# Attention scores of two heads side by side in plain fp32, on a ring of five PSUM banks

## The chip, the cores and the metric

The kernel runs on all 8 cores of one Trainium2 chip. Each core computes two of the sixteen batches and nothing is exchanged between them. The time is in device microseconds (us), that of the slowest core. Every core has TensorE (PE, with its weight loads as PEld), VectorE (DVE), ScalarE (ACT), GpSimd (POOL) and SyncE (SP), which here only issues DMAs. PSUM has eight banks of 512 fp32 columns on 128 partitions.

## The reference, cut to what matters

```python
x = x + 0.5 * ffn(layernorm(x), Wr, Wi, Wo)      # 8 experts, the best 2 of each token
x = x + attn(layernorm(x), W_qkv, W_o)
x = x + 0.5 * ffn(layernorm(x), Wr, Wi, Wo)

def attn(x, W_qkv, W_o):                         # x (16, 512, 128), 16 heads of 64
    Q, K, V = per head: x @ W_qkv.T
    first 32 of the 64 dims of Q and K: qk * cos + rotate_half(qk) * sin
    scores = Q @ K.T, causal mask, / 8
    out = softmax(scores) @ V
    return concat(out) @ W_o.T                   # all of it in fp32
```

## The kernel before, in words

A core holds its two batches of 512 tokens and walks through 16 pairs of heads (8 of each batch). Each engine has its own program; the order on each is written out by hand, and semaphores tie them together. `body` loops over the pairs `p`. The tables `EXTRAS`, `VECTOR` and `ROUTE_EXP` hang the other work (value projections V, experts Y1 and Y2, output projection O, transposes T of the normed tokens, router logits L, layer norms S and A, ranking G and gates P of the router) into named places of the pairs: `mid`, `post`, `end`, `late` on all engines, `a` to `f` on VectorE.

For one head `scores` makes four score tiles of 128 queries against 128, 256, 384 and 512 keys, in three units: tile 3 (512 keys), tiles 2 and 0 (384 and 128), tile 1 (256). Q and K are held as a high part in fp32r and a remainder, laid so that one matmul of 128 rows covers K's high and low part at once; each tile takes two matmuls, with `Q_hi` (L515) and `Q_lo` (L517), over one head. Only the first pair is computed otherwise: plain fp32 on the 64 rows of its head (L512), one head after the other. The trace shows a plain fp32 matmul as two records. For the parts ScalarE writes `K_hi` (L803) and both `Q_hi` (L811), GpSimd subtracts `K_lo` (L1325) and both `Q_lo` (L1335, L1341), and six DMAs on SP's queue move halves between the row groups (`place`, L1506 to L1514).

`maxima` (L1139) adds the causal mask, writes the masked scores to SBUF and takes the row maximum; `exps` (L767) takes the exponential and the row sum; `turn_probs` (L534) transposes a head's ten 128x128 blocks on TensorE; `copy_pt` (L779) brings them to `probsT`, three copies a head; `weigh_values` (L556) multiplies with V, both heads of a pair into the two 64-column halves of the array, also plain fp32. `invert`, `spread_den` (L567) and `copy_r` make the divisor, `normalise` (L1163) writes `OT`, and `out_project` (L587) follows for every second pair. `project` (L476, L477, L480) makes the Q and K of the pair two ahead, and `rotate` (L1088, L1089), `swap_halves` (L1098) and `sum_rotated` (L1313) turn them.

PSUM banks 0, 1, 2 are those of the score units, with part of the transposed blocks; banks 5 and 6 hold the rest of the transposed blocks; banks 3 and 4 are a ring of two for everything shared (V, Y, O, T, L, R, Q, K); bank 7 holds the weighted values. On TensorE a pair goes: scores of head 2p units 0 and 1, the ten transposes of the head before, unit 2, `mid`, projection, `weigh_values` of the pair before, `spread_den`, `post`, scores of head 2p+1 units 0 and 1, the transposes of head 2p, unit 2, `end`, `late`.

Of the kernel before, what the change touches and what calls it, by code (L numbers as in the profile page):

```python
# [29 lines left out]
SCORE_AT = {3: (0, 0), 2: (1, 512), 0: (1, 896), 1: (2, 1024)}  # L30
SCORE_UNITS = [[3], [2, 0], [1]]


PROBT_AT = {2: (0, 0), 0: (1, 256), 1: (2, 768), 3: (2, 1152)}
PROBT_UNITS = [[2], [0], [1, 3]]
PROBT_WIDTH = [256, 512, 512]
PROB_COLS = 1280

# [50 lines left out]
    (0, 'c'): [('S1', 1), ('A1', 1)],  # L89
# [37 lines left out]
def whole_order():  # L127
    order = list(PROLOGUE)
    for b in range(B):
        for p in range(NPAIR):  # L130
            started = not b == p == 0
            sh, pn = after(p, 2)
            qk = [("Q", b + sh, pn), ("K", b + sh, pn)] if b + sh < B else []

            def slot(name):
                return [(k, b + x, i) for k, x, i in extras(p, name, b == 0, b == B - 1)]

            sh, pp = before(p)
            order += slot("mid") + (qk + [("R", b + sh, pp)] if started else []) + slot("post") + slot("end")
            order += (qk if not started else []) + slot("late")  # L140
    return order + [("R", B - 1, NPAIR - 1)] + [(k, B - 1, i) for k, _, i in EPILOGUE]
# [16 lines left out]
def reader_of(unit):  # L158
    kind, b, p = unit
    if kind in ("Q", "K") and (b, p) == (0, 1):  # L160
        return "act"
    return READER.get(kind, "dve")
# [24 lines left out]
def build(nc, x, w_qkv, w_o, w_r, w_i, w_out, cos_q, sin_q, cos_k, sin_k, ident_d, rank_d, mask_d, out):  # L187
    outer = ExitStack()
    with outer:
# [23 lines left out]
        with ExitStack() as st:  # L213
# [3 lines left out]
            def asem(name):  # L217
                return sem(name, st)
# [41 lines left out]
            rot = asb("rot", [P, 2, 4, S])  # L260

            Q_hi = asb("Q_hi", [P, 2, 2, S], F32R)
            Q_lo = asb("Q_lo", [P, 2, 2, S], F32R)
            K_hi = asb("K_hi", [P, S], F32R)
            K_lo = asb("K_lo", [P, S], F32R)
            K_both = asb("K_both", [P, 2, 2, S], F32R)
            probs = asb("probs", [P, 2, PROB_COLS])
            probsT = asb("probsT", [P, 2, PROB_COLS])
# [9 lines left out]
            spare = probsT[:, :, :].rearrange("p a c -> p (a c)")  # L278
# [36 lines left out]
            first_raw, raw_ready, halved, padded, rotated, turned_half, qk_sum = (  # L315
                asem(n) for n in ("first_raw", "raw_ready", "halved", "padded", "rotated", "turned_half", "qk_sum"))
            qk_high, low_done, qk_done, k_hi_moved, k_lo_moved, q_moved = (
                asem(n) for n in ("qk_high", "low_done", "qk_done", "k_hi_moved", "k_lo_moved", "q_moved"))
# [8 lines left out]
            PROBT_COL = [3 * BANK - PROBT_WIDTH[0], 5 * BANK, 6 * BANK]  # L327


            first_q, first_k = OT[:, NPAIR - 2, :], OT[:, NPAIR - 1, :]  # L330

            raw = {"Q": R[:, :], "K": inv_wide[:, :, :].rearrange("p i d -> p (i d)")}
# [20 lines left out]
            def moved(pair):  # L353
                return pair * 2 * 16


            def turn_of(k, n):
                return 1 + (n == 0 if k == 1 else n == 2)


            def head_no(b, shift, h):
                return (b + shift) * H + h
# [11 lines left out]
            with nc.Block() as block:  # L374

                @block.tensor
                def _(pe):
# [14 lines left out]
                    def keep_warm(o, n):  # L392

                        for _ in range(n):
                            pe.matmul(o, Q_lo[:, 0, 0, 0:P], Q_lo[:, 0, 1, :], start=True, stop=True)  # L395
# [87 lines left out]
                    def scores(b, h, units, start=False):  # L483


                        r, a, k = (h // 2) % 2, h % 2, head_no(b, 0, h)
                        pair = pair_no(b, 0, h // 2)
                        if pair == 0:

                            pe.wait_ge(qk_sum, 2)  # L490
                        elif a == 0 and units[0] == 0:

                            pe.wait_ge(qk_done, pair)

                            pe.wait_ge(q_moved, moved(pair))

                            pe.wait_ge(k_hi_moved, moved(pair))

                            pe.wait_ge(k_lo_moved, moved(pair))
                        for u in units:  # L500
                            if not start:

                                pe.wait_ge(max_done, k * 3 - 2 + u)
                                if u == 2:

                                    pe.wait_ge(pt_copied, k * 3 - 2)

                            for i in SCORE_UNITS[u]:
                                at, n, q = SCORE_AT[i][1], (i + 1) * P, slice(i * P, (i + 1) * P)
                                first_of_unit = i == SCORE_UNITS[u][0]  # L510
                                if pair == 0:
                                    mm = pe.matmul(flat[:, at:at + n], first_q[OWN[a], q], first_k[OWN[a], 0:n],  # L512
                                                   start=first_of_unit, stop=(i == SCORE_UNITS[u][-1]), skip_group_check=True)
                                    continue
# [1062 lines left out]
```

## Time and profile before

| | |
|---|---|
| three runs | 277.23 us median (273.13 to 284.08) |
| the profiled execution | 274.89 us |
| its span on the slowest core, first to last instruction | 271.6 us (the eight cores: 267.8 to 271.6) |
| TensorE | 240.7 us busy (89%) |
| VectorE | 204.8 us (75%) |
| ScalarE | 184.8 us (68%) |
| GpSimd | 152.1 us (56%) |
| DMA | 17.5 MB moved, of which 4.89 MB read from and 0.52 MB written to HBM |

The execution's time is 3.3 us more than the span, for what lies around the first and the last instruction. Busy times of one engine count overlapping instructions once. A matmul is drawn with its way through the array, so the next one starts before it ends: the distance between two starts is what a matmul costs a full engine.

### The profile page before, as it was taken

The numbers are of one execution on the slowest core, as the hardware profiler recorded it, in microseconds if no ns is written. First come the engines' busy times: TensorE is split into PE (matmuls) and PEld (weight loads), VectorE is DVE, ScalarE is ACT, GpSimd is POOL, SyncE is SP. The second block draws the span as 40 slices with busy tenths as digits, with TensorE's granted clock in tenths as the row PEclk, the third lists the DMA queues.
The fourth block names the chain that finished last, engine by engine and source line by source line (L and its number), as shares of the span: only waits on it lengthen the run. The fifth ranks groups of instructions, "written<-read, shape, count | busy, mean of one in ns | idle before, by whom it ended". The sixth has DMA issues, their size and how long they took to land.

```text
span 271.6 us, 4703 instructions; the slowest of 8 cores (267.8 to 271.6 us)
## 1 busy us (share of the span) xinstructions
PE 240.7 (89%) x1405; PEld 185.2 (68%) x1405; DVE 204.8 (75%) x681; ACT 184.8 (68%) x503; POOL 152.1 (56%) x143
## 2 busy tenths in 40 slices
PE   6995859989997999987999999697999969999980
PEld 4784525666875696955878697576879747877860
DVE  2597463789899696999877589878888993661696
ACT  1256117458967676787898887789897959872733
POOL 5035896534375849986656547344653744504474
PEclk9999775699998999999999999889999988999996
DMA  5990001303150403231413404031514313100011
GB/s 119 308 291 3 0 2 40 77 0 82 39 116 3 95 21 70 51 87 31 116 43 76 100 18 116 4 92 26 117 23 97 77 43 80 36 4 0 0 32 45
DMA packets 11528, 17.51 MB, mean 64 GB/s; under 512 B 2032, under 2 KB 4336, under 8 KB 11376
## 3 DMA queue, kind: packets, MB, share of 16 engines
q1 hardware_dynamic: 10944, 17.02, 25.3%
q10 hardware_dynamic: 560, 0.20, 0.3%
q8 instruction: 11, 0.18, 0.3%
q14 instruction: 13, 0.11, 0.1%
HBM read 4.89 MB, written 0.52 MB: 20 GB/s over the span
## 4 chain that ended last, share of the span: by engine, by line
PE 48%; DVE 13%; ACT 8%; issue 3%; DVEq 0%
PE banks L556 10%; PE banks L534 10%; PE banks L587 5%; PE banks L517 5%; ACT probs L767 5%; PE banks L515 4%; ACT probsT L779 3%; PE banks L567 3%; PE banks L476 2%; PE banks L395 2%; PE banks L480 2%; PE banks L477 2%; DVE X L1062 2%; DVE probs L1139 1%; PE banks L388 1%
## 5 line engine op out<-in xcount | busy, mean ns | idle before, releaser
L1139 DVE CUSTOM_DVE_ANT_0 probs<-banks,causal 128x512 f32<-128x512 f32 (+3 forms) x128 | 57.2, 488 | 31.4 <-PE banks L517 24.8
L767 ACT ACTIVATE probs<-probs,negmax 128x512 f32<-128x512 f32 (+3 forms) x128 | 70.6, 557 | 14.2 <-DVE negmax L1139 14.0
L779 ACT ACTIVATE probsT<-banks 128x512 f32<-128x512 f32 (+1 forms) x96 | 47.0, 522 | 26.4 <-PE banks L534 25.8
L1313 POOL TENSOR_TENSOR rot<-rot 128x512 f32<-128x512 f32 x30 | 38.6, 1286 | 40.1 <-DVE rot L1098 38.9
L534 PE MATMUL banks<-ident,probs 128*128 128x128 f32 x320 | 45.3, 293 | 4.3 <-ACT probs L767 4.3
L515 PE MATMUL banks<-K_both,Q_hi 128*128 128x512 f32 (+1 forms) x120 | 42.1, 351 | 2.6 <-DVE negmax L1139 2.3
L534 PEld LDWEIGHTS banks<-ident,probs 128*128 128x128 f32 x320 | 37.9, 150 | 5.4 <-ACT probs L767 5.0
L556 PE MATMUL banks<-probsT,V 128*64 128x512 f32 (+3 forms) x256 | 38.1, 440 | 0.0
L517 PE MATMUL banks<-K_both,Q_lo 128*128 128x512 f32 (+1 forms) x120 | 36.3, 327 | 0.0
L556 PEld LDWEIGHTS banks<-probsT,V 128*64 128x64 f32 x256 | 17.0, 137 | 22.6 <-issue 19.9
L1325 POOL TENSOR_TENSOR K_lo<-rot,K_hi 128x512 fp32r<-128x512 f32 x15 | 19.3, 1284 | 23.4 <-issue 21.5
L515 PEld LDWEIGHTS banks<-K_both,Q_hi 128*128 128x128 f32 x120 | 23.0, 192 | 6.7 <-issue 3.0
L767 ACT ACTIVATION_READ_ACCUMULATOR probs<-probs,negmax 128x1 f32 x128 | 24.7, 193 | 0.0
L517 PEld LDWEIGHTS banks<-K_both,Q_lo 128*128 128x128 f32 x120 | 23.3, 194 | 1.6
L395 PE MATMUL banks<-Q_lo 128*128 128x512 f32 x69 | 20.9, 456 | 2.8 <-POOL Q_lo L1412 2.6
L1335 POOL TENSOR_TENSOR Q_lo<-rot,Q_hi 64x512 fp32r<-64x512 f32 x15 | 19.1, 1275 | 7.3 <-ACT Q_hi L811 6.9
L1098 DVE STREAM_SHUFFLE rot<-rot 128x512 f32<-128x512 f32 x30 | 20.9, 739 | 0.0
L1341 POOL TENSOR_TENSOR Q_lo<-rot,Q_hi 64x512 fp32r<-64x512 f32 x15 | 19.4, 1295 | 2.2
L1088 DVE TENSOR_TENSOR rot<-banks,tables 128x512 f32<-128x512 f32 x28 | 19.1, 681 | 0.3 <-PE banks L480 0.3
L395 PEld LDWEIGHTS banks<-Q_lo 128*128 128x128 f32 x69 | 14.7, 221 | 6.4 <-POOL Q_lo L1412 2.6
L1089 DVE TENSOR_TENSOR rot<-banks,tables 128x512 f32<-128x512 f32 x28 | 19.0, 679 | 0.0
L811 ACT ACTIVATE Q_hi<-rot 64x512 fp32r<-64x512 f32 x30 | 18.7, 624 | 0.4
(116 smaller groups left out, 458.0 us busy)
## 6 DMA issues: line engine op xcount, KB each, us to landing
K_both<-K_hi SPq DMA_DIRECT2D x30, 128.0 KB, 2.3
K_both<-K_lo SPq DMA_DIRECT2D x30, 128.0 KB, 2.3
Q_hi<-Q_hi SPq DMA_DIRECT2D x30, 128.0 KB, 2.3
wn<-in_L_attn_W_qkv_dram SPq DMA_DIRECT2D x1, 1024.0 KB, 8.7
probsT<-in_L_ffn_Wi_dram SPq DMA_DIRECT2D x2, 256.0 KB, 4.4
probsT<-in_L_ffn_Wo_dram SPq DMA_DIRECT2D x2, 256.0 KB, 6.9
wn<-in_L_attn_W_qkv_dram SPq DMA_DIRECT2D x1, 512.0 KB, 11.2
WoT<-in_L_attn_W_o_dram SPq DMA_DIRECT2D x1, 512.0 KB, 11.5
```

What stands on the lines that cost most here:

```text
L395: pe.matmul(o, Q_lo[:, 0, 0, 0:P], Q_lo[:, 0, 1, :], start=True, stop=True)
L515: pe.matmul(flat[:, at:at + n], Q_hi[:, r, a, q], K_both[:, r, a, 0:n], start=first_of_unit, stop=False, skip_group_check=True)
L517: mm = pe.matmul(flat[:, at:at + n], Q_lo[:, r, a, q], K_both[:, r, a, 0:n], start=False, stop=(i == SCORE_UNITS[u][-1]), skip_group_check ...
L534: mm = pe.transpose(flat[:, col:col + P], probs[:, h % 2, at:at + P], ident[:, :])
L556: mm = pe.matmul(banks[a * DK:(a + 1) * DK, O_BANK, j * P:S], V[:, j, hd * DK:(hd + 1) * DK], probsT[:, a, at:at + S - j * P], start=(n == ...
L767: ex = act.activation(probs[:, h % 2, cols], probs[:, h % 2, cols], ACT.Exp, scale=-1.0, bias=negmax[:, h % 2, i:i + 1], accum_out=den[:, ...
L779: act.activation(probsT[:, h % 2, at:at + n], flat[:, PROBT_COL[u]:PROBT_COL[u] + n], ACT.Copy).then_inc(pt_copied, 1)
L1098: dve.stream_shuffle(rot[:, r, n + 1, :], rot[:, r, n + 1, :], mask=swap).then_inc(turned_half, 1)
L1139: mx = dve.tensor_tensor_reduce(probs[:, h % 2, cols], flat[:, cols], causal[:, S - (i + 1) * P:S], -1.0, 3e38, ALU.add, ALU.min, negmax[: ...
L1313: pool.tensor_tensor(rot[:, r, n, :], rot[:, r, n, :], rot[:, r, n + 1, :], ALU.add).then_inc(qk_sum, 1)
L1325: pool.tensor_tensor(K_lo[:, :], rot[:, r, 2, :], K_hi[:, :].bitcast(F32), ALU.subtract).then_inc(low_done, 1)
L1341: pool.tensor_tensor(Q_lo[OWN[1], r, 1, :], rot[OWN[1], r, 0, :], Q_hi[OWN[1], r, 1, :].bitcast(F32), ALU.subtract).then_inc(qk_done, 1)
```

## The change

- `scores` does both heads of a pair at once, in plain fp32: head 0 on rows 0 to 63, head 1 on rows 64 to 127, alternating, each into a bank of its own. No fp32r parts, no moves: `high_k`, `high_q`, `low_k`, `low_q` and SP's `place` are gone.
- Every unit of a head takes the next bank of a ring of five (0, 1, 2, 5, 6). Its transposed blocks go back into the same bank over the scores. `copy_pt` copies them by tile (four copies a head), and `probsT` is laid out by key block.
- A pair goes on TensorE: unit 0 of both heads, transposes of unit 2 of the pair before, Q, `mid`, unit 1, K, `weigh_values`, transposes of unit 0, `spread_den`, unit 2, `post`, transposes of unit 1 of head 0, `end`, those of head 1, `late`.
- VectorE's `rotate` makes the cosine product and shuffles Q or K straight from PSUM; the sine product is made on GpSimd in `sum_rotated`, ahead of the sum. `rot` has three slots in place of two. The table's sign is turned over.
- The norm apply `A1` moves from place `c` to `e` of pair 0, and `own "e"` ahead of `invert`.
- The matmuls that keep the clock up (`keep_warm`) read a `zeros` tile.

```diff
-SCORE_UNITS = [[3], [2, 0], [1]]
-PROBT_UNITS = [[2], [0], [1, 3]]
-PROBT_WIDTH = [256, 512, 512]
+UNITS = [[3], [2, 0], [1]]
+SCORE_AT = {3: 0, 2: 0, 0: 3 * P, 1: 0}
+UNIT_BANKS = [0, 1, 2, 5, 6]
...
-    (0, 'c'): [('S1', 1), ('A1', 1)],
+    (0, 'c'): [('S1', 1)],
+    (0, 'e'): [('A1', 1)],
...
+                    def scores(b, p, u):
+                        pair, r = pair_no(b, 0, p), pair_no(b, 0, p) % 3
+                        if u == 0:
+                            pe.wait_ge(qk_sum, 2 * pair + 2)
+                        taken_before = unit_no(pair, u, 1) - len(UNIT_BANKS)
+                        if taken_before >= 0:
+                            pe.wait_ge(pt_copied, taken_before + 1)
+                        for i in UNITS[u]:
+                            at, n, q = SCORE_AT[i], (i + 1) * P, slice(i * P, (i + 1) * P)
+                            for a in range(2):
+                                mm = pe.matmul(unit_bank(pair, u, a)[:, at:at + n], rot[OWN[a], r, 0, q], rot[OWN[a], r, 2, 0:n],
+                                               start=(i == UNITS[u][0]), stop=(i == UNITS[u][-1]), skip_group_check=True)
+                                if i == UNITS[u][-1]:
+                                    mm.then_inc(scores_ready, 1)
...
+                            scores(b, p, 0)
                             if started:
+                                turn_probs(b, sh, pp, 2)
+                                if more:
+                                    project(b, nsh, pn, ("Q",))
                             run(extras(p, "mid", first, last), b)
+                            scores(b, p, 1)
                             if started:
                                 if more:
-                                    project(b, nsh, pn)
+                                    project(b, nsh, pn, ("K",))
                                 weigh_values(b, sh, pp, first and p == 1)
+                            turn_probs(b, 0, p, 0)
+                            if started:
                                 spread_den(b, sh, pp)
+                            scores(b, p, 2)
                             run(extras(p, "post", first, last), b)
-                            scores(b, h + 1, (0, 1))
-                            turn_probs(b, 0, h, not started)
-                            scores(b, h + 1, (2,))
+                            turn_probs(b, 0, p, 1, (0,))
                             run(extras(p, "end", first, last), b)
+                            turn_probs(b, 0, p, 1, (1,))
...
+                                copy_pt(b, sh, pp, 2)
+                            exps(b, p, 0)
+                            route_exps(b, p, "mid", first, last)
                             run(extras(p, "mid", first, last), b, first)
+                            exps(b, p, 1)
+                            copy_pt(b, 0, p, 0)
                             if started:
                                 copy_r(b, sh, pp, first and p == 1)
                             run(extras(p, "post", first, last), b, first)
+                            exps(b, p, 2)
+                            copy_pt(b, 0, p, 1, (0,))
                             run(extras(p, "end", first, last), b, first)
+                            copy_pt(b, 0, p, 1, (1,))
...
-                        dve.tensor_tensor(rot[:, r, n + 1, :], o, tables[:, n + 1, :], ALU.mult).then_inc(rotated, 1)
-                        dve.tensor_tensor(rot[:, r, n, :], o, tables[:, n, :], ALU.mult).then_inc(shared_read_dve, 1)
+                        dve.tensor_tensor(rot[:, r, n, :], o, tables[:, n, :], ALU.mult)
+                        dve.stream_shuffle(rot[:, r, n + 1, :], o, mask=swap).then_inc(shared_read_dve, 1)
...
+                            maxima(b, p, 0)
                             own(b, p, "a", first, last)
+                            if not started:
+                                rotate(0, 0, 1, 0)
+                            elif more:
+                                rotate(b, nsh, pn, 0)
                             run(extras(p, "mid", first, last), b)
                             own(b, p, "b", first, last)
+                            maxima(b, p, 1)
+                            if started and more:
+                                rotate(b, nsh, pn, 2)
                             own(b, p, "c", first, last)
                             own(b, p, "d", first, last)
+                            maxima(b, p, 2)
+                            run(extras(p, "post", first, last), b)
                             if started:
                                 normalise(b, sh, pp, first)
                             run(extras(p, "end", first, last), b)
+                            own(b, p, "e", first, last)
+                            invert(b, 0, p)
...
+                        pool.tensor_tensor(rot[:, r, n + 1, :], rot[:, r, n + 1, :], tables[:, n + 1, :], ALU.mult
+                                           ).then_inc(sin_done, 1)
...
-                        pool.memset(Q_lo[:, :, :, :].bitcast(F32), 0.0).then_inc(padded, 1)
+                        pool.memset(zeros[:, :].bitcast(F32), 0.0).then_inc(padded, 1)
```

## Rows read from the trace of the kernel before

**Rows 1.** The page, busy time, share of the span and instructions of each engine.
```profile
PE 240.7 (89%) x1405; PEld 185.2 (68%) x1405; DVE 204.8 (75%) x681; ACT 184.8 (68%) x503; POOL 152.1 (56%) x143
```

**Rows 2.** Busy time by stretch, slowest core; PEclk is the granted clock.
```profile
38.10:58.80 20.70, 19.54 (x54) 11.84 (x55) 13.01 (x45) 10.80 (x27) 11.32 (x10) 0.67 0.17 39
58.80:242.87 184.07, 171.87 (x1122) 135.34 (x1120) 150.72 (x496) 148.38 (x402) 106.90 (x92) 0.97 0.26 61
242.87:272.00 29.13, 21.25 (x117) 16.72 (x117) 17.27 (x60) 12.40 (x44) 14.29 (x19) 0.91 0.06 18
```

**Rows 3.** Timeline of TensorE, one head: start, length, then the instruction.
```profile
131.47 0.48 PE L515 MATMUL banks<-K_both,Q_hi 128*128 128x512 f32 x1
...
132.55 1.28 PE L534 MATMUL banks<-ident,probs 128*128 128x128 f32 x10
133.58 0.36 PE L515 MATMUL banks<-K_both,Q_hi 128*128 128x256 f32 x1
...
133.91 1.95 PE L587 MATMUL banks<-WoT,OT 128*128 128x128 f32 x16
```

**Rows 4.** The same, where the first pair's scores end.
```profile
38.16 4.60 PE L512 MATMUL banks<-OT 64*128 64x512 f32 x8 [3.05 <-DVE OT L1125]
42.70 0.79 PE L388 MATMUL banks<-W_hi,xT_hi 128*128 128x512 f32 x1
...
45.55 3.78 PE L512 MATMUL banks<-OT 64*128 64x512 f32 x6
49.26 2.39 PE L534 MATMUL banks<-ident,probs 128*128 128x128 f32 x10
51.59 0.70 PE L512 MATMUL banks<-OT 64*128 64x256 f32 x2
52.22 0.50 PE L388 MATMUL banks<-W_hi,xT_hi 128*128 128x512 f32 x1
```

**Rows 5.** The same, around the weighted values of a pair.
```profile
128.20 0.39 PE L477 MATMUL banks<-xT_hi,W_lo 128*128 128x512 f32 x1
128.43 0.40 PE L480 MATMUL banks<-xT_lo,W_hi 128*128 128x512 f32 x1
128.75 2.37 PE L556 MATMUL banks<-probsT,V 128*64 128x512 f32 x16
131.06 0.66 PE L567 MATMUL banks<-ident,inv_wide 128*128 128x128 f32 x4
```

**Rows 6.** Timeline of TensorE, its waits: in brackets idle time and releaser.
```profile
123.02 0.49 PE L408 MATMUL banks<-ident,xn 128*128 128x128 f32 x2 [1.64 <-DVE xn L956]
...
173.20 0.66 PE L408 MATMUL banks<-ident,xn 128*128 128x128 f32 x4 [2.29 <-ACT V L755]
...
222.72 2.40 PE L534 MATMUL banks<-ident,probs 128*128 128x128 f32 x10 [1.21 <-ACT probs L767]
```

**Rows 7.** Groups by line: busy us, mean ns; then idle before and releaser.
```profile
L1139 DVE CUSTOM_DVE_ANT_0 probs<-banks,causal 128x512 f32<-128x512 f32 (+3 forms) x128 | 57.2, 488 | 31.4 <-PE banks L517 24.8 <-PE banks L512 6.3
L767 ACT ACTIVATE probs<-probs,negmax 128x512 f32<-128x512 f32 (+3 forms) x128 | 70.6, 557 | 14.2 <-DVE negmax L1139 14.0
L779 ACT ACTIVATE probsT<-banks 128x512 f32<-128x512 f32 (+1 forms) x96 | 47.0, 522 | 26.4 <-PE banks L534 25.8
L1313 POOL TENSOR_TENSOR rot<-rot 128x512 f32<-128x512 f32 x30 | 38.6, 1286 | 40.1 <-DVE rot L1098 38.9
L1098 DVE STREAM_SHUFFLE rot<-rot 128x512 f32<-128x512 f32 x30 | 20.9, 739 | 0.0
L1088 DVE TENSOR_TENSOR rot<-banks,tables 128x512 f32<-128x512 f32 x28 | 19.1, 681 | 0.3 <-PE banks L480 0.3
L811 ACT ACTIVATE Q_hi<-rot 64x512 fp32r<-64x512 f32 x30 | 18.7, 624 | 0.4
```

**Rows 8.** Timeline of VectorE: gates P1 and the maximum behind them.
```profile
78.42 0.19 DVE L1006 TENSOR_REDUCE total<-expo 128x4 f32<-128x32 f32 x1
...
81.42 0.69 DVE L1139 CUSTOM_DVE_ANT_0 probs<-banks,causal 128x512 f32<-128x512 f32 x1
```

More of the change, by code:

```diff
@@ L158, in reader_of @@
 def reader_of(unit):
[L159 to L162, printed above, removed]
+    return READER.get(unit[0], "dve")
 class Banks:
@@ L481, in project @@
                                       ).then_inc(shared_ready, 1)
[L483 to L514, printed above, removed]
-                                pe.matmul(flat[:, at:at + n], Q_hi[:, r, a, q], K_both[:, r, a, 0:n],
-                                          start=first_of_unit, stop=False, skip_group_check=True)
-                                mm = pe.matmul(flat[:, at:at + n], Q_lo[:, r, a, q], K_both[:, r, a, 0:n],
-                                               start=False, stop=(i == SCORE_UNITS[u][-1]), skip_group_check=True)
-                            mm.then_inc(scores_ready, 1)
@@ new lines, in copy_pt @@
+                    def copy_pt(b, sh, p, u, heads=(0, 1)):
+                        pair = pair_no(b, sh, p)
+                        for a in heads:
+                            act.wait_ge(pt_ready, unit_no(pair, u, a) + 1)
+                            for i in UNITS[u]:
+                                of = unit_bank(pair, u, a)[:, SCORE_AT[i]:SCORE_AT[i] + (i + 1) * P]
+                                cp = act.activation(probsT[:, a, 0:i + 1, i * P:(i + 1) * P],
+                                                    of.rearrange("p (j c) -> p j c", c=P), ACT.Copy)
+                            cp.then_inc(pt_copied, 1)
@@ L1458, in body @@
-                            for slot in ("post", "end", "late"):
-                                run(extras(p, slot, first, last), b, last and p == NPAIR - 1 and slot == "late")
+                            roots(b, p, "a", first, last)
+                            if not started:
+                                sum_rotated(0, 0, 1, 0)
+                            elif more:
+                                sum_rotated(b, nsh, pn, 0)
+                            run(extras(p, "mid", first, last), b)
@@ new lines, in body @@
+                            roots(b, p, "b", first, last)
+                            if started and more:
+                                sum_rotated(b, nsh, pn, 2)
+                            roots(b, p, "cd", first, last)
+                            for slot in ("post", "end"):
+                                run(extras(p, slot, first, last), b)
+                            if not started:
+                                sum_rotated(b, nsh, pn, 0)
+                                sum_rotated(b, nsh, pn, 2)
@@ L1460, in body @@
+                            run(extras(p, "late", first, last), b, last and p == NPAIR - 1)
                             roots(b, p, "ef", first, last)
```

294 lines of the change are left out of this document (80 added, 214 removed).

## The prediction

> **What bounds the kernel now.** I read the page's busy times first [rows 1]. TensorE is busy for 89% of the span; no other engine reaches 80%. An average over stages with different limits says little, so the stretches come next [rows 2]. From 58.8 us, where the second pair's scores begin, to 242.87 us, where the last pair's are done, TensorE is busy for 171.87 of 184.07 us: 93%, idle for 12.2 us. There VectorE and ScalarE have 33 and 36 us to spare. A change in this stretch moves the end by what it does to TensorE's own work, or to those 12.2 us; work taken off the others is worth only what it takes out of them. The granted clock is 0.97 here. As it is either 1.2 or 2.4 GHz, 6% of the stretch (11 us) ran at the lower one, which cost 5.5 us at most. The stretch ahead of it, 38.1 to 58.8 us, is the first pair's: busy as well, but at 0.67.
>
> Then I read what the 12.2 us wait for [rows 6]. The long ones are few: transposes of normed tokens (1.64 us for the norm on VectorE, 2.29 us for a shared bank that ScalarE had yet to read), and the places behind the router's gates. Gates hold VectorE from 78.42 to 81.42 us, 3.0 us, ahead of a maximum [rows 8]; then the exponentials are late, then the transposes (behind the second such gates, 1.21 us before the one at 222.72). That one also takes 2.40 us for ten blocks where 1.28 is usual [rows 3, 6]: the clock had fallen.
>
> **TensorE: the scores.** Units 0 and 1 of a head cost 132.55 - 131.47 = 1.08 us, unit 2 133.91 - 133.58 = 0.33 us: 1.41 us a head, 2.82 us a pair, changes of kind of matmul included [rows 3]. Ten transposes cost 1.03 us, so 0.103 each; their number stays.
>
> The new form is not shown as such, but its two halves are. Plain fp32 on 64 rows is what L512 does, one head after the other: 42.70 - 38.16 = 4.54 us a head at the lower clock, so 2.27 us at the full one [rows 4]. Plain fp32 with both heads at once, in the two column halves, is what L556 does: 131.06 - 128.75 = 2.31 us for the same 1280 columns of both heads [rows 5]. So the two halves run side by side there, and I take it that the two row halves do so too. What is the share of fixed cost? Unit 2 alone, 256 columns, took 52.22 - 51.59 = 0.63 us at what reads like the full clock [rows 4]. With 2.31 for 1280 columns that gives 1.64 ns a column and 0.21 us for each block of such matmuls, until the next kind runs. Entering one costs 0.09 us: L480's matmul has 0.32 us to itself where the one before it had 0.23 [rows 5]. The new scores of a pair are three blocks: 1280 x 1.64 ns = 2.10, plus 3 x 0.30, plus 0.09 since Q now follows transposes: 3.09 us against 2.82. Over the 15 pairs behind the first: **+4.0 us**. Bounds: 2.8 a pair if half of the switches hide behind weight loads (0), 3.5 if loads of 128 weight columns for two tiles get in the way (+10), and 5.0 if the heads don't overlap (+33, a rival below).
>
> The trace shows 0.2 us lost wherever a block on half of the array ends [rows 4, 5]. The Trainium skill, TensorEngine Tiling (Array Packing), section Key Properties, says that changing the tiling mode drains TensorE; the rows agree, and it speaks against cutting one tiled block a pair into four. The Trainium skill, TensorE: Matmul & The Clock Gate, section LDWEIGHTS, puts a weight load at its columns / 1.2 ns: an estimate from it is 107 ns for the 128 columns here where L556 loads 64, which for a block's first loads would make some 0.1 us more, +4.5 us in all; no row here has two such loads side by side.
>
> **The other engines.** ScalarE loses `high_k` and `high_q`, three instructions a pair (L811 624 ns each [rows 7]), and gains two small copies a pair, near 0.2 us each by the part of a copy that doesn't depend on width. VectorE loses one product of 0.68 us for each of Q and K, and the shuffle of 0.74 us now reads PSUM [rows 7]; I leave its time. GpSimd loses three subtractions a pair and gains two products, at 1.29 us an operation [rows 7]. SP loses six DMAs a pair. None of them is the bound, so by themselves these are worth 0; they matter in the waits.
>
> **The waits, by a walk along a pair.** Time 0 is the start of unit 0. TensorE: unit 0 to 1.1, four transposes to 1.5, Q to 2.3, unit 1 to 3.5, K to 4.2, weighted values to 6.6 (2.4 with entry), eight transposes to 7.4, denominators to 7.8, unit 2 to 8.5, eight transposes to 9.3; then what `mid` to `late` add. VectorE: a maximum is 57.2 / 128 = 0.45 us, so unit 0 to 2.2, Q's two instructions 1.3 to 3.8 (they wait for Q), unit 1 (four) to 5.5, K's two behind it. ScalarE: an exponential is 70.6 / 128 = 0.55 us [rows 7]; those of unit 1 end near 6.8, and only then, by its order, can it copy the blocks of unit 0, two copies of 0.55. Unit 2's scores claim the bank that the first of these copies frees, near 7.7. They fit with 0.1 us to spare. Unit 0 of the next pair claims the bank of unit 1's first head: the copy stands behind the exponentials of unit 2 (until 10.1) and ends near 10.7. TensorE is there at 9.3 plus extra work. Most pairs have 1.4 us or more of it, pair 2 of the last batch has none (wait 1.5), pair 5 little (0.7).
>
> Into this walk VectorE's extra tasks go, all at `a` or `b`, ahead of the maxima of unit 1. The gates (3.0 us [rows 8]) move these to 8, the exponentials to 9, the copy to 9.7: unit 2 waits some 2.6 us, twice. The norm at `a` and `b` of pair 1 does the same for 1.8 us, and the V copy behind unit 2 costs 0.5 more. The transposes of pair 5 still wait for their norm, about 2.2. With 0.15 us in the other pairs: 5.2 + 2.3 + 2.2 + 1.5 + 0.7 + 1.3 = 13.2 us in place of 12.2: **+1 us**. Of the 12.2, the old waits at the bank of V shrink (2.29 to 0.5), but new ones of the same length come at the ring. I leave the clock's 5.5 us as they are.
>
> **The first pair.** Its scores fall from two times 4.54 us at the lower clock to about half, as both heads go at once. But here it isn't TensorE's work that counts. V(0, 1) now claims a bank that VectorE's `rotate` frees only after both maxima of unit 0, and unit 2 waits for `copy_pt` behind the exponentials of unit 1. Walked with the clock at 1.2 GHz, the pair takes 20 to 21 us as before (20.7 [rows 2]), with six more transposes done in it: **0**, between -3 and +2. TensorE sat idle for 3.05 us ahead of it, for VectorE's last sum [rows 4]; GpSimd no longer makes products beside that sum, from which I take between 0 and 1 us: **-0.6**. The tail: ten transposes behind the warming matmuls become four, six are done before them; 0.
>
> **Sum.** 4.0 + 1.0 - 0.6 = +4.4 us. Span 271.6 + 4.4 = 276.0, and with the 3.3 us around it 279.3 against the profiled execution's 274.89; I say 279. That execution lies 0.8% below the median of the three runs (277.23), so the same change on the median would read 281.6. A measurement of this kernel can tell about 2% from no change: 269.4 to 280.4 counts as within.
>
> **Rivals.**
> 1. *The relief wins* (faster). For it: 39 us of VectorE's and GpSimd's exchange on L1313 and 26 us of L779's waiting are chains of small hand-overs [rows 7] that the new order shortens, and my walk uses the old durations, measured beside a busy GpSimd. If the 12.2 us fall to 5, the clock then costs 3 in place of 5.5, and the blocks are near 2.82: -7.2 - 2.5 - 0.6 = -10, time 265.
> 2. *The ring closes in every pair* (slower). The walk leaves 0.1 us between the copy of unit 0 and unit 2's claim. It decides as soon as unit 1's exponentials end after 6.9 us: ScalarE's order holds the copy behind them. 0.6 to 0.7 us late in 14 pairs are +9 on top of my sum: 288.
> 3. *The heads don't overlap on rows* (slower). L512 ran one head at a time, so no row shows two row halves at work, only column halves. Price: 2.1 us in 15 pairs, +32: 311. Against it: each head has its own bank and its own rows. The Trainium skill, TensorEngine Tiling, section Restrictions and Gotchas, says that different row tiles can't access one PSUM bank at the same time; the ring gives neighbouring numbers to the heads, so this does not bite.
>
> **Chances.** Forecast 0.50 (range 272 to 288), relief 0.26, ring 0.12, no overlap 0.12. The likeliest is the forecast's own, 279. The range 263 to 292 leaves out the missing overlap and the edges of the others, 2 in 10. Within 2%: 0.30 of the forecast, 0.03 of the relief, 0.02 of the ring: 0.35. Faster: 0.23 + 0.01 = 0.24. Slower: 0.19 + 0.12 + 0.10 = 0.41.
>
> **What would show it.** Score matmuls of both heads starting in pairs, a pair's three blocks 3.1 us from start to start of the next kind; idle before unit 2's scores of 2 to 3 us in the pairs with gates, released by the copy to `probsT`; TensorE still over 90% busy between the second pair and the last; the second pair's scores starting near 58 us. The prediction is wrong if the blocks cost under 2.6 or over 3.6 us, or if the idle time in that stretch is under 8 or over 18 us.

## The result

The changed kernel takes 277.52 us (median of 4 runs, 277.11 to 278.04). The kernel before, on the same chip, takes 275.40 (median of 4, 273.13 to 284.08). Some executions of any kernel fall into a slower state, and every ratio and interval in this document is of the fast ones alone; here these are 273.13 and 273.57 us of the kernel before and all four of the changed one. The ratio is 1.0154, with a 95% interval of 1.0121 to 1.0186: slower by about 4 us, more than the scatter and less than the 2% taken as no change. The profiled execution took 278.04 us, where 279 was forecast, with a span of 275.9 us, where 276.0 was forecast. The overhead around the span was 2.1 us this time and not 3.3.

The page first, then the stretches cut at the same events as in [rows 1, 2]: first scores, second pair's scores, warming matmuls of the tail.

```profile
PE 244.9 (89%) x1405; PEld 163.9 (59%) x1405; DVE 186.5 (68%) x625; ACT 159.1 (58%) x488; POOL 125.7 (46%) x124
```

```profile
36.12:58.17 22.05, 18.38 (x61) 11.43 (x61) 11.99 (x45) 9.72 (x27) 8.49 (x7) 0.61 0.00 0
58.17:247.73 189.56, 177.95 (x1122) 115.25 (x1122) 134.50 (x442) 126.24 (x392) 86.50 (x77) 0.98 0.00 1
247.73:276.00 28.27, 20.57 (x112) 15.96 (x111) 17.07 (x59) 11.21 (x40) 14.28 (x19) 0.93 0.07 19
```

Every engine but TensorE is relieved: VectorE by 18 us, ScalarE by 26, GpSimd by 26. TensorE is the one that gained work, and it is the bound. Between the second pair and the last it is busy for 177.95 us where it was 171.87 (+6.1), and idle for 11.6 where it was 12.2 (-0.6): +5.5. The first pair starts 2.0 us earlier and lasts 1.4 us longer, so the second begins 0.6 us earlier. The tail, to the end of the span, takes 28.2 us where it took 28.7.

Where the 6.1 us come from is read off TensorE's timeline, in a pair with gates. Take differences of starts, as the lengths shown are modelled.

```profile
70.94 1.13 PE L487 MATMUL banks<-rot 64*128 64x512 f32 x4
72.00 0.66 PE L501 MATMUL banks<-ident,probs 128*128 128x128 f32 x4
72.41 0.47 PE L466 MATMUL banks<-xT_hi,W_hi 128*128 128x512 f32 x1
...
73.28 1.14 PE L487 MATMUL banks<-rot 64*128 64x384 f32 x8
74.35 0.50 PE L466 MATMUL banks<-xT_hi,W_hi 128*128 128x512 f32 x1
...
75.25 2.38 PE L518 MATMUL banks<-probsT,V 128*64 128x512 f32 x16
77.55 1.09 PE L501 MATMUL banks<-ident,probs 128*128 128x128 f32 x8
78.48 0.60 PE L529 MATMUL banks<-ident,inv_wide 128*128 128x128 f32 x4
81.42 0.70 PE L487 MATMUL banks<-rot 64*128 64x256 f32 x4 [2.34 <-ACT probsT L741]
82.06 1.09 PE L501 MATMUL banks<-ident,probs 128*128 128x128 f32 x8
82.90 0.48 PE L378 MATMUL banks<-M_hi,xT_hi 128*128 128x512 f32 x1
```

The blocks take 1.06, 1.07 and 0.64 us: 2.77, plus three entries of 0.09 and the one of Q (0.08), 3.12 a pair where the forecast had 3.09 and the kernel before 2.82 [rows 3]. Unit 0 does 2 x 512 columns in 1.06 us, so the two row halves run side by side. The twenty transposes of a pair now stand in three groups, 0.41, 0.93 and 0.84 us: 2.18, where two times ten took 2.06 [rows 3]. The eight behind the weighting, which works on 64-column tiles, take 0.09 us more than the eight behind a score block. Over 15 pairs the blocks make +4.5 and the transposes +1.8, together 6.3 against 6.1 measured. The 6.1 also holds what the clock changed (0.97 before, 0.98 now), which this sum leaves out.

The long waits of the same engine, in the same view, but for the first of 2.34 us at 81.42, which the rows above show:

```profile
120.39 0.70 PE L487 MATMUL banks<-rot 64*128 64x256 f32 x4 [0.43 <-ACT probsT L741]
...
122.91 1.01 PE L398 MATMUL banks<-ident,xn 128*128 128x128 f32 x4 [0.79 <-DVE xn L882]
...
172.59 0.74 PE L487 MATMUL banks<-rot 64*128 64x256 f32 x4 [3.44 <-ACT probsT L741]
...
188.70 1.13 PE L487 MATMUL banks<-rot 64*128 64x512 f32 x4 [1.25 <-ACT probsT L741]
...
223.06 0.70 PE L487 MATMUL banks<-rot 64*128 64x256 f32 x4 [2.34 <-ACT probsT L741]
```

The table of waits sums them: `probsT` releases scores 8 times, for 11.9 us in all (1.55 of them in the first pair). The waits of [rows 6] for a shared bank and for late exponentials are gone; the ring has taken their place at nearly the same sum.

One core's profile hides how regular this is. Medians over the eight cores, from the same three events in each core's timeline:

| kernel | first pair, us | second to last pair, us |
|---|---|---|
| before | 20.7 | 182.7 |
| before, late tasks | 20.7 | 180.8 |
| changed | 20.8 | 189.2 |
| changed, late tasks | 20.4 | 182.9 |
| the same, V bank earlier | 18.2 | 184.3 (182.6 to 184.5) |
| the same, copy earlier too | 17.3 | 179.1 |

The profiled core of before was one of its slower ones (184.07 against 182.7): on the medians the main stretch grew by 6.5 us and not by 5.5. All eight cores of before are idle for 12 us of it, but four run it at a granted clock of 0.99 (181.1 to 182.0 us) and four at 0.97 (183.5 to 184.0); the changed kernel's eight are all at 0.98, so a part of the 6.5 us is the clock's.

### The profile page after: what moved, and what is told of

Read it like the earlier page. It is cut to its first block, busy times and chain, and to the rows that moved or that the text cites. A ratio compares the mean times of both kernels' runs of the same rounds, so it can differ in the third digit from the quotient of the medians.

```text
span 275.9 us, 4431 instructions; the slowest of 8 cores (272.6 to 275.9 us)
## 1 busy us (share of the span) xinstructions
PE 244.9 (89%) x1405; PEld 163.9 (59%) x1405; DVE 186.5 (68%) x625; ACT 159.1 (58%) x488; POOL 125.7 (46%) x124
## 4 chain that ended last, share of the span: by engine, by line
PE 63%; DVE 15%; ACT 9%; POOL 5%; issue 5%; DMA 2%; SPq 0%; DVEq 0%; POOLq 0%; ACTq 0%
PE banks L487 14%; PE banks L501 12%; PE banks L518 10%; ACT probs L729 5%; PE banks L549 5%; PE banks L378 4%; PE banks L380 3%; PE banks L379 3%; DVE probs L1053 3%; PE banks L466 2%; POOL W_lo L1287 2%; ACT probsT L741 2%; DMA probsT<-in_L_ffn_Wo_dram 2%; PE banks L385 2%; DVE rot L1013 2%
## 5 line engine op out<-in xcount | busy, mean ns | idle before, releaser
L729 ACT ACTIVATE probs<-probs,negmax 128x512 f32<-128x512 f32 (+3 forms) x128 | 70.5, 553 | 41.9 <-DVE negmax L1053 41.9
L1218 POOL TENSOR_TENSOR rot<-rot,tables 128x512 f32<-128x512 f32 x30 | 38.3, 1278 | 76.8 <-DVE rot L1013 76.0
L741 ACT ACTIVATE probsT<-banks 128x512 f32<-128x512 f32 (+3 forms) x128 | 47.3, 431 | 31.1 <-PE banks L501 31.0
L487 PE MATMUL banks<-rot 64*128 64x512 f32 (+3 forms) x256 | 50.2, 491 | 14.0 <-ACT probsT L741 11.9
L487 PEld LDWEIGHTS banks<-rot 64*128 64x128 f32 x256 | 21.6, 193 | 31.9 <-ACT probsT L741 18.3
L1012 DVE TENSOR_TENSOR rot<-banks,tables 128x512 f32<-128x512 f32 x30 | 20.6, 686 | 3.0 <-PE banks L470 3.0
L385 PE MATMUL banks<-zeros 128*128 128x512 f32 x69 | 21.0, 456 | 1.3 <-POOL zeros L1292 1.3
L1013 DVE STREAM_SHUFFLE rot<-banks 128x512 f32<-128x512 f32 x30 | 22.0, 734 | 0.0
L466 PE MATMUL banks<-xT_hi,W_hi 128*128 128x512 f32 x32 | 15.9, 497 | 1.6 <-issue 1.3
L549 PE MATMUL banks<-WoT,OT 128*128 128x128 f32 x128 | 15.7, 276 | 0.0
L549 PEld LDWEIGHTS banks<-WoT,OT 128*128 128x128 f32 x128 | 15.1, 192 | 0.4 <-issue 0.2
```

The costliest lines, as they stand in the source:

```text
L385: pe.matmul(o, zeros[:, 0:P], zeros[:, :], start=True, stop=True)
L487: mm = pe.matmul(unit_bank(pair, u, a)[:, at:at + n], rot[OWN[a], r, 0, q], rot[OWN[a], r, 2, 0:n], start=(i == UNITS[u][0]), stop=(i == U ...
L549: mm = pe.matmul(o[:, i * P:(i + 1) * P], OT[:, p, i * P:(i + 1) * P], WoT[:, p, :], start=(p == pairs[0] and (i == 0 or last and i == QT ...
L729: ex = act.activation(probs[:, a, cols], probs[:, a, cols], ACT.Exp, scale=-1.0, bias=negmax[:, a, i:i + 1], accum_out=den[:, p % 2, i, a: ...
L741: cp = act.activation(probsT[:, a, 0:i + 1, i * P:(i + 1) * P], of.rearrange("p (j c) -> p j c", c=P), ACT.Copy)
L1013: dve.stream_shuffle(rot[:, r, n + 1, :], o, mask=swap).then_inc(shared_read_dve, 1)
```

## The experiments

All were run beside the kernel before on the same chip; each ratio is to its runs there.

**1. The gates and the norms behind unit 1.** VectorE's tasks move from `b`, ahead of the maxima of unit 1, to `c`, behind them.

```diff
-    (1, 'b'): [('A2', -1)],
+    (1, 'c'): [('A2', -1)],
-    (2, 'b'): [('P1', 1)],
+    (2, 'c'): [('P1', 1)],
-    (5, 'b'): [('P2', -1), ('S', 1)],
+    (5, 'c'): [('P2', -1), ('S', 1)],
```

> The changed kernel, with the gates, the norm statistics and the norm apply of places b (pairs 1, 2, 5) behind the maxima of unit 1 and K's rotation. Theory (the three long waits of TensorE before unit 2, 2.34 + 3.44 + 2.34 = 8.1 us, come from these tasks through ScalarE's order and the ring): they shrink to what the next pair's claim still feels, 3 to 4 us in all, and the low clock behind two of them goes too (1 to 2 us); span 5 to 7 us less than the changed kernel's 275.9, so about 270, a little faster than the kernel before. Rival (the time is TensorE's own work, the waits are made good elsewhere): 275 to 276.

Measured: 271.93 us, ratio 0.9952 (0.9926 to 0.9979), span 269.8. The stretches, and then the waits:

```profile
36.03:57.34 21.31, 17.23 (x61) 10.58 (x61) 11.99 (x45) 9.64 (x27) 8.47 (x7) 0.70 0.00 1
57.34:241.59 184.25, 176.56 (x1122) 113.83 (x1121) 134.32 (x442) 126.26 (x392) 86.63 (x77) 0.99 0.00 1
```

```profile
81.84 1.13 PE L487 MATMUL banks<-rot 64*128 64x512 f32 x4 [0.54 <-ACT probsT L741]
...
166.64 0.70 PE L487 MATMUL banks<-rot 64*128 64x256 f32 x4 [0.29 <-ACT probsT L741]
...
171.73 1.05 PE L398 MATMUL banks<-ident,xn 128*128 128x128 f32 x4 [1.95 <-ACT V L719]
...
184.96 1.13 PE L487 MATMUL banks<-rot 64*128 64x512 f32 x4 [1.25 <-ACT probsT L741]
...
220.85 1.13 PE L487 MATMUL banks<-rot 64*128 64x512 f32 x4 [1.52 <-ACT probsT L741]
```

The three long waits at unit 2 (2.34, 3.44, 2.34) are gone or down to 0.29; idle time falls from 11.6 to 7.7 us, and busy time by 1.4 as the granted clock rises from 0.98 to 0.99. So they were VectorE's tasks, passed on through maxima, exponentials and the copy behind them, as the first theory says (a span of about 270 us was expected). Half of the 8.1 us comes back elsewhere: unit 0 now waits 0.54 and 1.52 us where it didn't, besides the 1.25 that stay, and the transposes of the normed tokens wait 1.95 us for a shared bank that ScalarE's V copy frees, which the changed kernel, with 3.44 us of waiting just ahead of them, doesn't show.

**2. The same four moves in the kernel before**, in three runs.

> The kernel before, with the same tasks moved from b to c, that is behind the first maximum of the second head. Theory (the old order feels the gates through the maxima that free its banks): the waits of 2.0 and 2.7 us at the gates and the low clock behind them shrink by half, span 268 to 270. Rival (there they only change place): 271 to 272.

> The kernel before with the same four tasks moved from place b to c, once more, as the earlier run gave no pair of runs to compare. If the late tasks help only because the changed kernel's ring waits for the exponentials ahead of unit 2, the kernel before gains at most the 1.6 and 2.3 us waits of pairs 5 and of the V bank: 272 to 273.5 us. If late tasks are simply better whatever the ring, it gains as the changed kernel did, 2%: 268 us.

> The kernel before with the four late tasks again, for a narrower interval beside the versions of the changed kernel on the same chip. Theory A: the late tasks are worth 1.2% there, ratio 0.988 as measured, so that most of what they give the changed kernel is not the change's doing and the change itself still costs about 1 to 2 us with them. Theory B: under 0.5% there, ratio above 0.995, and with them the changed kernel is the faster one.

The first and third of these give no ratio (medians 284.69 and 284.19 us; the third's two lowest are 270.80 and 271.64). The second gave 271.73 us, between the two times expected for it, ratio 0.9877 (0.9803 to 0.9951), with a span of 269.5, inside the 268 to 270 us expected for the first. So the late tasks help the kernel before as well, by about 2 us of its main stretch in the medians; in the changed kernel they are worth 6.4. Of the 2 us, 1.1 are idle time (12.1 to 11.0); the rest goes with the clock, which is 0.99 on seven of the eight cores and not on four. With them in both, the change costs about 2 us in the main stretch, and the two ratios just touch: the change alone isn't the faster kernel, and may be the slower.

**3. The sine product back on VectorE**, the rest of the change as it is.

```diff
-  dve.stream_shuffle(rot[:, r, n + 1, :], o, mask=swap)
+  dve.tensor_tensor(rot[:, r, n + 1, :], o, tables[:, n + 1, :], ALU.mult)
+  dve.stream_shuffle(rot[:, r, n + 1, :], rot[:, r, n + 1, :], mask=swap)
-  pool.tensor_tensor(rot[:, r, n + 1, :], rot[:, r, n + 1, :], tables[:, n + 1, :], ALU.mult)
-  pool.tensor_tensor(rot[:, r, n, :], ..., ALU.add)
+  pool.tensor_tensor(rot[:, r, n, :], ..., ALU.subtract)
```

> The changed kernel, with the sine product made on VectorE from PSUM ahead of the shuffle, and only the difference on GpSimd. Theory A (VectorE's small SBUF operations stand still beside GpSimd's products: norm apply 3.17 us for four where 1.1 us is seen without; gates 3.0 us): the norm apply of pair 1 falls by 1 to 2 us, but 0.68 us are added ahead of the maxima of unit 1 in each pair, which the walk has no room for: +0.5 us in most of 14 pairs, span 280 to 283. Theory B (VectorE has room in every pair): no loss, and the shorter norm shows, span 273 to 275.

Measured: 277.97 us, ratio 1.0162 (1.0107 to 1.0218), the changed kernel's own. The span of 276.2 us lies between the two theories; where the product stands is worth nothing in the sum. VectorE's timeline shows the one half of the reason. First the norm apply of pair 1 of the last batch in the changed kernel, then here:

```profile
165.42 0.73 DVE L1013 STREAM_SHUFFLE rot<-banks 128x512 f32<-128x512 f32 x1
166.09 3.17 DVE L882 TENSOR_SCALAR xn<-X,meanvar,rstd 128x128 f32<-128x128 f32 x4
169.19 0.54 DVE L1053 CUSTOM_DVE_ANT_0 probs<-banks,causal 128x384 f32<-128x384 f32 x1
```

```profile
165.22 0.68 DVE L1013 TENSOR_TENSOR rot<-banks,tables 128x512 f32<-128x512 f32 x1
165.82 0.68 DVE L1014 TENSOR_TENSOR rot<-banks,tables 128x512 f32<-128x512 f32 x1
...
167.05 2.15 DVE L883 TENSOR_SCALAR xn<-X,meanvar,rstd 128x128 f32<-128x128 f32 x4
169.12 0.54 DVE L1057 CUSTOM_DVE_ANT_0 probs<-banks,causal 128x384 f32<-128x384 f32 x1
```

VectorE gets one product more (0.6 us), and the four small instructions on SBUF take 1.0 us less, with one GpSimd instruction beside them and not two; with none they take 1.11 us (the norm apply at 122.42 of the changed kernel). The pair's first maximum starts at 162.17 and 162.59, so the maxima of unit 1 come 7.0 and 6.5 us behind it, and unit 2 waits less:

```profile
172.53 0.70 PE L488 MATMUL banks<-rot 64*128 64x256 f32 x4 [2.96 <-ACT probsT L742]
```

That is 2.96 us and not 3.44, and 1.84 and 2.10 and not 2.34 twice at the gates. The other half: two more pairs wait ahead of unit 2 (1.04 us where it was 0.43, 0.49 where it was nothing), so that `probsT` is waited for in all 11.7 us in place of 11.9. In the medians the main stretch is 0.3 us shorter and the first pair 0.6 us longer.

The Trainium skill, SBUF — State Buffer, section Who interferes with whom, says that VectorE and GpSimd share one pair of SBUF ports as a lock, which VectorE's `tensor_scalar` in a two-port mode needs and an instruction with at most one SBUF input outside such modes does not; whoever comes second stands still. The trace agrees: 1.0 us for each GpSimd instruction of 1.27 us, and nothing on a maximum that reads its scores from PSUM (384 columns take 0.55 us in the mean, nine of them beside GpSimd at work and nine with it idle, in the changed kernel's main stretch).

**4. ScalarE's load put back**: three copies a pair of the size of the removed `high_k` and `high_q` into a tile that nobody reads.

```diff
   exps(b, p, 0)
+  if started:
+      act.activation(junk[:, 0, :], tables[:, 0, :], ACT.Copy)
+      for half in range(2):
+          act.activation(junk[OWN[half], 1 + half, :], tables[OWN[half], 0, :], ACT.Copy)
   route_exps(b, p, "mid", first, last)
```

> The changed kernel, with three copies a pair (one of 128 and two of 64 partitions, 512 columns) on ScalarE behind the exponentials of unit 0, as much as the fp32r parts took before; what they write is not used. If ScalarE's relief was worth nothing: the same within 1 us. By the walk (exponentials of unit 1 can start 0.7 us after those of unit 0 end, so 1.9 us of copies delay them by 1.2): the ring closes in every pair, +1 us in 14 pairs, span 288 to 292.

Measured: 282.99 us, ratio 1.0357 (1.0312 to 1.0402), span 281.0. The line of the waits (us, times, longest), 11.9 in 8 in the changed kernel:

```profile
PE banks L488 <- ACT probsT L742: 16.5, 11, 3.4
```

ScalarE is busy for 183.5 us, as it was in the kernel before (184.8), so this is its relief undone: worth some 5 us of the changed kernel, neither nothing nor the 12 us and more of the walk. The ring waits at three more places, but not in every pair. The walk had left 0.1 us of room ahead of unit 2; with 1.6 us a pair more on ScalarE ahead of that copy it would have waited 15 times, so the room was larger. Most of the load goes into ScalarE's own idle time: of the 24 us added, 15.5 are gone from its waiting ahead of exponentials (41.9 us in the changed kernel, 26.4 here).

**5. The K projection ahead of unit 1**, on the version of experiment 1, to price the change of tiling.

```diff
   run(extras(p, "mid", first, last), b)
+  if started and more:
+      project(b, nsh, pn, ("K",))
   scores(b, p, 1)
   if started:
-      if more:
-          project(b, nsh, pn, ("K",))
       weigh_values(b, sh, pp, first and p == 1)
```

> The late-tasks version, and in it the K projection of the pair after next goes ahead of the second score unit and not behind it, so that this unit (64-row tiles) is followed straight by the weighing of the values (64-column tiles). What is disputed is the price of going between tiled and untiled matmuls, 0.21 us out of a block and 0.09 into one in the trace. Theory A: the price is for every change of tiling, whatever it is between (64 rows to 64 columns counts as one): a pair loses one exit and one entry only if the two tiled forms are alike, so here the block after unit 1 still shows 0.1 to 0.3 us; and unit 1 comes 1.4 us later in every pair, its exponentials too, so that idle time ahead of unit 2 grows from 6 us to 10 or more: 274 to 277 us. Theory B: the price is between tiled and untiled alone: 15 x 0.3 = 4.5 us less of TensorE time; with some idle time given back 268 to 271 us.

Measured: 272.67 us, ratio 0.9954 (0.9913 to 0.9994), as without it. The main stretch:

```profile
57.87:242.10 184.23, 174.04 (x1121) 114.75 (x1121) 135.15 (x442) 126.23 (x392) 86.50 (x77) 0.99 0.01 1
```

```profile
71.88 0.47 PE L466 MATMUL banks<-xT_hi,W_hi 128*128 128x512 f32 x1
...
73.44 1.14 PE L487 MATMUL banks<-rot 64*128 64x384 f32 x8
74.51 2.37 PE L518 MATMUL banks<-probsT,V 128*64 128x512 f32 x16
```

Two answers. Unit 1 still takes 1.07 us to the start of the weighting: the exit is paid between two tiled forms as well, so theory A holds for it. What goes is one entry and one way out of transposes: Q and K together take 1.56 us and not 0.87 + 0.90. That is 0.2 us a pair and shows as 2.5 us less busy time, but idle time rises from 7.7 to 10.2. Either TensorE's work saved ahead of a closed ring is only waited for later, or unit 1, which now starts behind K and so 0.7 us later in its pair, makes the exponentials late; this run doesn't part the two.

**6. The bank of V(0, 1) freed earlier** in the first pair, on experiment 1.

```diff
   rotate(0, 0, 1, 2)
+  rotate(0, 0, 1, 0)
   ...
-  if not started:
-      rotate(0, 0, 1, 0)
-  elif more:
+  if started and more:
       rotate(b, nsh, pn, 0)
```

> The late-tasks version, and the bank of the second V tile is freed earlier in the first pair: VectorE's two rotation steps on Q of pair 1 go ahead of the loop, in front of the first maxima. Theory A: the 1.12 us that the first pair waits for that bank (rot of line 1013) goes, and the wait for the probabilities after it grows by at most 0.5: first pair 21.3 us or less in place of 22.05, 271 us. Theory B: the rotation put ahead of the first maxima delays the exponentials by its 1.0 us, and the wait only moves to the transposes: no change, 272 us.

Measured: 271.38 us, ratio 0.9852 (0.9767 to 0.9938). The wait of 1.12 us for that bank is gone; unit 2's wait behind it is 2.43 us, on the slowest core and on core 0. The first pair's median falls by 2.1 us (table above), more than the wait, as the clock rises sooner on some cores: over the pair it is 0.90 on three, 0.81 on two and 0.69 on three, where without the edit it was 0.70 to 0.83. On the slowest core the pair got shorter by 0.4 us only, and the interval of the ratio overlaps with that of experiment 1. The main stretch isn't touched; its two lengths in the table, 182.6 and 184.3, differ by the clock alone, as two cores of this kernel show:

```profile
53.53:236.16 182.63, 174.94 (x1121) 113.14 (x1121) 134.23 (x442) 126.30 (x392) 86.67 (x77) 1.00 0.00 1
```

```profile
56.65:240.91 184.26, 176.58 (x1121) 113.98 (x1121) 134.30 (x442) 126.37 (x392) 86.62 (x77) 0.99 0.00 1
```

Both are idle for 7.7 us; a clock of 0.99 and not 1.00 is 1.6 us of busy time. The later kernels keep this edit.

**7. The heads of unit 1 in turn** and not alternating: `for a in range(2)` outside of `for i in UNITS[u]` and not inside it.

> After, but within a score unit all tiles of one head go first, then all of the other head; only unit 1 has two tiles a head (384 and 128 columns), so only it changes. Theory A (in order, overlap only of neighbours): the second head's 384 columns begin only when the first head's 128 have begun, so the unit takes 384 + 512 columns of 1.64 to 1.7 ns, about 1.6 us and not 1.07: +0.5 us in 16 pairs, +8 us, 285 us. Theory B (each half of the rows has a queue of its own, so order is free): 1.07 us as before, 277.5 us.

Measured: 277.60 us, ratio 1.0108 (1.0070 to 1.0147). Unit 1 there:

```profile
72.78 1.14 PE L487 MATMUL banks<-rot 64*128 64x384 f32 x8
73.85 0.50 PE L466 MATMUL banks<-xT_hi,W_hi 128*128 128x512 f32 x1
```

1.07 us, as when they alternate, so theory B: the order inside this block is free.

**8. All three edits**, and then **ScalarE's copy ahead of the exponentials of unit 2**, with the K order and without.

```diff
-  exps(b, p, 2)
   copy_pt(b, 0, p, 1, (0,))
+  exps(b, p, 2)
```

> The late tasks, the earlier V bank in the first pair and the K projection ahead of unit 1, all three. The last alone saved 2.5 us of TensorE's busy time in 15 pairs, and all of it came back as idle time (10.2 in place of 7.7 us), because unit 0 of the next pair then waited for ScalarE's copies. Theory A (the waits are those of the ring and stay): as the version without it, 271.4 us, ratio 0.990. Theory B (the gain was only lost to scatter): 269 us.

> As the kernel with all three, and ScalarE copies the first head's unit 1 out of its bank before the exponentials of unit 2 and not behind them. In the trace of the late-tasks version ScalarE stood idle 1.1 to 2.0 us ahead of those exponentials while that bank's transposes were done, and unit 0 of the next pair waited 0.54, 1.25 and 1.52 us for the copy (unit 0 is the sixth unit after it in a ring of five). Theory A: these waits go and the 2.5 us of the K order become time: 267 to 269 us, idle time in the main stretch under 8 us. Theory B: the exponentials of unit 2 come 0.7 us later where the transposes are late, and T2 of the next pair waits instead: no change, 271 us.

> As the kernel with the early copy, but the K projection stays behind unit 1 as in the changed kernel: late tasks, earlier V bank, early copy. It tells apart what the early copy is worth alone from what it frees of the K order. Theory A (both count): the waits before unit 0 go (about 3 us against 271.4), but a pair pays one more entry of 0.21 us than with the K order, 15 x 0.21 = 3 us of TensorE time: 269 to 271 us. Theory B (the K order is worth nothing even now): 268.2 us, as with it.

Measured, in the order of the expectations: all three edits 270.82 us, ratio 0.9912 (0.9879 to 0.9945); with the early copy besides 268.19, ratio 0.9794 (0.9740 to 0.9848); with the early copy but K behind unit 1, on another chip, 264.17, ratio 0.9677 (0.9617 to 0.9737). This one is the last kernel. First ScalarE with the late tasks alone, then with the early copy (the last kernel):

```profile
78.38 0.61 ACT L751 ACTIVATE R<-banks 128x512 f32<-128x512 f32 x1
80.07 0.51 ACT L729 ACTIVATE probs<-probs,negmax 128x256 f32<-128x256 f32 x1 [1.08 <-DVE negmax L1053]
...
81.07 1.18 ACT L741 ACTIVATE probsT<-banks 128x384 f32<-128x384 f32 x4
```

```profile
75.66 0.60 ACT L751 ACTIVATE R<-banks 128x512 f32<-128x512 f32 x1
76.78 0.66 ACT L741 ACTIVATE probsT<-banks 128x384 f32<-128x384 f32 x2 [0.52 <-PE banks L501]
77.46 0.51 ACT L729 ACTIVATE probs<-probs,negmax 128x256 f32<-128x256 f32 x1
```

The copy fills what was idle time. In the last kernel's main stretch one wait before unit 0 is left, of 0.40 us, where there were three of 0.54 to 1.52:

```profile
178.53 1.13 PE L487 MATMUL banks<-rot 64*128 64x512 f32 x4 [0.40 <-ACT probsT L741]
```

```profile
36.44:54.57 18.13, 14.70 (x61) 9.45 (x61) 11.94 (x45) 9.50 (x27) 8.51 (x7) 0.82 0.00 0
54.57:233.73 179.16, 174.83 (x1122) 113.09 (x1121) 133.79 (x440) 126.37 (x392) 86.55 (x77) 1.00 0.00 1
```

Idle time is 4.3 us where the changed kernel had 11.6, and at a clock of 1.00 the same 1122 matmuls take 3.1 us less. With the early copy the K order is still worth nothing, and is even the slower of the two (268.19 against 264.17), against both theories. On its four cores with a clock of 1.00 the main stretch takes 178.9 to 179.3 us, as without it (179.1 to 179.2 on all eight): 2 us less busy time and 2 us more idle time, as in experiment 5. What makes it the slower one goes with the clock: its other four cores are at 0.99 and take 180.4 to 180.7 us, and its first pair, which the K order doesn't touch, is 1 us longer in the median. Why the clock was lower there wasn't settled.

## Why the prediction was right, and where it was not

- **The bound, and that relief elsewhere is worth little by itself: right.** 18 to 26 us less on three engines, and the kernel is slower.
- **The blocks, +4.0: right.** 3.12 us a pair for 3.09, with the exit (0.21 us), the entry (0.09 us) and the 1.64 ns a column as read from other rows. The load of 128 weight columns for two tiles cost nothing that shows. The Trainium skill, TensorE: Matmul & The Clock Gate, section LDWEIGHTS, puts a load at its columns / 1.2 ns; the estimate from it was some 0.1 us more for each block's first loads, +4.5 us in all. The trace doesn't bear this estimate out: the three blocks together take 0.03 us more than the sum without it.
- **"Their number stays", for the transposes: a missing term of +1.8.** The number stayed, but they stand in three groups and not two, each behind a tiled block, and the eight behind the weighting take 0.93 us where eight times 0.103 were taken.
- **The waits, +1: measured -0.6, and the parts were off by more than the sum.** The gates cost 2.34 twice, for 2.6. The norm pair was mis-sized: 3.44 for 1.8 and 0.5 for the V copy, which did not show; `xn` alone holds VectorE for 3.17 us there, beside GpSimd, ahead of unit 1's maxima. The transposes of pair 5 waited 0.8 and not 2.2, unit 0 behind pair 2 of the last batch 1.25 for 1.5, and unit 0 behind pair 5 not at all, for 0.7. The small waits make 1.4, for 1.3.
- **The clock's 5.5 us "as they are": unchanged, as far as a share of 0.98 for 0.97 tells.** But it was an upper bound; the last kernel shows 3.1 us to be what the clock cost the changed one.
- **The first pair, 0, and its start, -0.6: the sum right by cancelling.** It starts 2.0 us earlier on the slowest core (1.5 on the medians), of which 0.9 are idle time ahead of the first scores (2.12 us, [rows 4] had 3.05); where the rest comes from wasn't separated. It lasts 1.4 us longer there (0.1 on the medians), with waits of 1.12 and 1.55 us. The tail gave 0.5 us where 0 was forecast.
- **Sum: +4.4 forecast, +4.3 measured on the slowest cores.** One term was missing, and of the waits the norm's, the transposes' and unit 0's were mis-sized with opposite signs, so that the sum comes this close is in part luck.
- **The rivals.** The heads overlap (3 is out). The ring doesn't close in every pair (2 is out): only where VectorE's tasks or ScalarE's order push it, even with 1.6 us a pair more on ScalarE. The relief (1) isn't there in this order of tasks, but its time of 265 us is what the last kernel reaches, once three orders on VectorE and ScalarE are fitted to the ring.

## What to carry to other kernels

When a change turns private buffers into a ring, walk each claim back to the instruction that frees the bank and look at what stands ahead of that one on its engine: here it was gates on VectorE and exponentials on ScalarE, and moving tasks, one rotation and one copy, with no work removed, turned 1.5% slower into 3.2% faster. Make the same cheap moves in the old kernel before comparing: the late tasks alone gave it 1.2%. Taking work off the bounding engine by the K order, before or after that, only lengthened its waits here. Count not only the instructions but the groups that they stand in, as a tiled block pays at both ends.

## What the hardware showed that was not expected

- Four VectorE instructions of 128x128 on SBUF take 1.11 us alone, 2.15 us beside one GpSimd instruction of 1.27 us and 3.17 us beside two of 1.27 to 1.29 us, so that each costs them about 1.0 us. With GpSimd busy 46% of the span, where such small instructions stand matters more than how long they are alone.
- Leaving a block of 64-row tiles costs the same 0.2 us whether an untiled matmul or a 64-column tile follows (unit 1 takes 1.07 us to the start of the next kind in both), and the order of the two heads' matmuls in it makes no difference (1.07 us again).
- Idle time can cost more than itself: from the changed kernel to the last, 7.3 us less idle time in the main stretch came with 3.1 us less busy time for the same matmuls, the granted clock going from 0.98 to 1.00. But the length of a wait doesn't decide it alone. In the changed kernel all eight cores wait 2.0 to 2.3 us ahead of unit 2 near 80 us, and the clock stays at 1.00; 2.3 us near 222 us are followed by a clock of 0.79 to 0.84 from 221 to 229 us on all eight. In experiment 1 all eight cores wait 1.95 us for the V copy; from 172.5 to 175.5 us one of them has 0.54 and the others 1.00. What decides between them isn't shown.
